# Group 0 of the attention: its four tiles turned by TensorE, its value passes at steps 7 to 10

## The edit

For group 0 alone the exponentials of tile t are written into `pt_raw[:, t]`. At steps 2 to 5 TensorE transposes each tile in eight 128x128 pieces, four to each bank of `value_sums`; ScalarE casts each bank to `pt_high` in the same step, and VectorE subtracts each bank to `pt_low` one step later (steps 3 to 6), after which the next tile may take the bank. The four turns, the moves, the wide casts and the GpSimd differences of group 0 are gone, and its value quarters stand at steps 7 to 10 instead of 11 to 14. The counts of `turned_ready` and `moved` shift by a group. All other groups are as before.

```diff
 LAST_LOW_STEPS = (PAIR + 3, PAIR + 4, PAIR + 5, PAIR + 6, PAIR + 6, PAIR + 6)
+FIRST_TURN_LAG, FIRST_LOW_LAG, FIRST_PV = 2, 3, 7
 BATCH_STATS = BANKS * SIX
...
         moved = [sem(f"moved{a}") for a in range(BLOCKS)]
+        first_turned_ready = sem("first_turned_ready")
+        first_half_ready = sem("first_half_ready")
+        first_part_ready = sem("first_part_ready")
         pt_high_ready = sem("pt_high_ready")
...
             return rows.rearrange("p (a t i) -> p t a i", a=BLOCKS, t=GROUP)
+
+        def first_slice(buffer, t, h):
+
+            tiles = slice(h * GROUP, (h + 1) * GROUP)
+            return buffer[:, 0, :, tiles, t * BLOCK:(t + 1) * BLOCK].rearrange("p a m i -> p m a i")
+
+        def by_block(rows):
+
+            return rows.rearrange("p (m a i) -> p m a i", a=BLOCKS, i=BLOCK)
...
-                    sp.wait_ge(turned_ready, (group + 1) * GROUP)
+                    sp.wait_ge(turned_ready, group * GROUP)
                     sp.sem_inc(sp_waits)
-                after(sp, pt_low_ready, (group - 1) * BLOCKS + a + 1 if not isinstance(group, int) or group else 0)
+                after(sp, pt_low_ready, (group - 1) * BLOCKS + a + 1)
...
-            for g in range(PAIR_GROUPS):
+            for g in range(1, PAIR_GROUPS):
                 moves(g, g % 2)
...
                 moves((PAIRS - 1) * PAIR_GROUPS + g, g % 2)
-            sp.wait_ge(turned_ready, (LAST_GROUP + 1) * GROUP)
+            sp.wait_ge(turned_ready, LAST_GROUP * GROUP)
             for a in range(2):
...
                     event = lagged(pair, j, SLAB_LAG + a)
+                    if isinstance(pair, int) and event == (0, 0):
+                        continue
                     if event and not (last and (event[0] * PAIR_GROUPS + event[1], a) in LAST_LOWS):
...
                 last_group = isinstance(group, int) and group == LAST_GROUP
-                act.wait_ge(moved[a], group * MOVE_COUNT + (16 if last_group else MOVE_COUNT))
+                act.wait_ge(moved[a], (group - 1) * MOVE_COUNT + (16 if last_group else MOVE_COUNT))
                 nc.scalar.copy(pt_high[:, buf, a].rearrange("p m i -> p (m i)"), pt_raw[:, a, :]).then_inc(pt_high_ready, 1)
+
+            def first_high_part(t):
+
+                for h in range(BANKS):
+                    n = t * BANKS + h
+                    act.wait_ge(first_turned_ready, n + 1)
+                    done = nc.scalar.copy(first_slice(pt_high, t, h), by_block(value_sums[h][:, :]))
+                    done.then_inc(first_half_ready, 1)
+                act.wait_ge(first_half_ready, (t + 1) * BANKS)
+                act.sem_inc(pt_high_ready)
...
-                after(act, turned_ready, tile - 1)
+                after(act, turned_ready, tile - 1 - GROUP)
                 s = j % SMALL
                 row, columns = probs[:, j % PROBS, :], scores[j % 2][:, :]
+                if isinstance(tile, int) and tile < GROUP:
+                    row = pt_raw[:, tile, :]
                 if by_quarter:
...
                 batch, parity, r = pair * 2, j // TILES, j % TILES
+                first = isinstance(pair, int) and pair == 0
                 for a in range(BLOCKS):
                     event = lagged(pair, j, SLAB_LAG + a)
-                    if event:
+                    if event and not (first and event == (0, 0)):
                         if last and a == 0 and event == (PAIRS - 1, PAIR_GROUPS - 1):
...
                 exponentials(pair * PAIR + j, j, by_quarter=last and j >= PAIR - GROUP)
+                if first and FIRST_TURN_LAG <= j < FIRST_TURN_LAG + GROUP:
+                    first_high_part(j - FIRST_TURN_LAG)
                 if r in CENTRE_STEPS and not (last and parity):
...
                     for a in range(BLOCKS):
-                        after(dve, moved[a], (group - 1) * MOVE_COUNT)
+                        after(dve, moved[a], (group - 2) * MOVE_COUNT)
                 dve.wait_ge(exp_ready, tile + 1)
-                nc.vector.transpose(by_key_tile(turned[:, buf, :, 0:QUARTER_ROW])[:, :, :, t, :].rearrange("p q m i -> p m q i"),
-                                    probs[:, j % PROBS, :].rearrange("p (m q j) -> p m q j", m=TILES, q=BLOCKS),
-                                    ).then_inc(turned_ready, 1)
+                if not (isinstance(tile, int) and tile < GROUP):
+                    nc.vector.transpose(by_key_tile(turned[:, buf, :, 0:QUARTER_ROW])[:, :, :, t, :].rearrange("p q m i -> p m q i"),
+                                        probs[:, j % PROBS, :].rearrange("p (m q j) -> p m q j", m=TILES, q=BLOCKS),
+                                        ).then_inc(turned_ready, 1)
                 if t == GROUP - 1:
...
+            def first_low_part(t):
+
+                for h in range(BANKS):
+                    n = t * BANKS + h
+                    dve.wait_ge(first_half_ready, n + 1)
+                    done = nc.vector.tensor_tensor(first_slice(pt_low, t, h), by_block(value_sums[h][:, :]),
+                                                   first_slice(pt_high, t, h).bitcast(F32), ALU.subtract)
+                    done.then_inc(first_part_ready, 1)
+                dve.wait_ge(first_part_ready, (t + 1) * BANKS)
+                dve.sem_inc(pt_low_ready)
+
             def step(pair, j, first=False, last=False):
...
                     row_max(pair * PAIR + j, j)
+                if first and FIRST_LOW_LAG <= j < FIRST_LOW_LAG + GROUP:
+                    first_low_part(j - FIRST_LOW_LAG)
                 event = lagged(pair, j, OUT_LAG)
...
                         after(pe, out_ready, group - 1)
+                        if isinstance(group, int) and group == 0:
+                            pe.wait_ge(first_part_ready, GROUP * BANKS)
                     if n == LOW_FROM:
...
-            def step(pair, j, last=False):
+            def first_turn(t):
+
+                pe.wait_ge(exp_ready, t + 1)
+                for h in range(BANKS):
+                    n = t * BANKS + h
+                    after(pe, first_part_ready, n + 1 - BANKS)
+                    for m in range(GROUP):
+                        token = (h * GROUP + m) * P
+                        done = nc.tensor.transpose(value_sums[h][:, m * P:(m + 1) * P], pt_raw[:, t, token:token + P], ident[:, :])
+                    done.then_inc(first_turned_ready, 1)
+
+            def step(pair, j, first=False, last=False):
                 parity, r = j // TILES, j % TILES
                     score_tile(pair * PAIR + j, pair * 2 + parity, j)
+                if first and FIRST_TURN_LAG <= j < FIRST_TURN_LAG + GROUP:
+                    first_turn(j - FIRST_TURN_LAG)
+                if first and FIRST_PV <= j < FIRST_PV + GROUP:
+                    value_quarter(0, 0, 0, j - FIRST_PV)
                 for q in range(GROUP):
                     event = lagged(pair, j, PV_LAG + q)
-                    if event:
+                    if event and not (first and event == (0, 0)):
                         group = event[0] * PAIR_GROUPS + event[1]
...
             for j in range(PAIR):
-                step(0, j)
+                step(0, j, first=True)
             with nc.Fori(1, PAIRS - 1, engines=(mybir.EngineType.PE,), hint_back_edge=True) as pair:
```

## What the kernel has to compute

```python
# x: (32, 128, 32, 32) f32; tokens n = 1024 per batch, channels c = 128
t = (x - mean) * rsqrt(var + EPS)            # mean, var per channel over batches and pixels
t = t * gamma + beta                         # then (B, 1024, 128)
kqv = t @ W_kqv.T + b_kqv
q, k, v = split(kqv, 3)
s = einsum('bnc,bmc->bnm', q, k) / sqrt(128)
o = einsum('bnm,bmc->bnc', softmax(s), v)
o = o @ W_proj.T + b_proj
return o (as B, C, H, W) + x
```

## The kernel as it stood

| | |
|---|---|
| median of 3 runs | 889.57 us (889.02 to 891.64) |
| profiled execution | 889.24 us, span 887.4 us |
| PE busy | 818.3 us (92%) |
| DVE busy | 807.1 us (91%) |
| ACT busy | 706.0 us (80%) |
| POOL busy | 676.3 us (76%) |
| granted TensorE clock | 0.994 of full |
| turns of VectorE (L595) | x256, 1230 ns each |
| row maxima (L584) | x256, 1201 ns each |

### One profiled run, no edit

One profiled execution on the slowest core, in us unless ns is written; L12 is line 12 of the kernel. 1 busy time (PEld: TensorE's weight loads), 2 busy tenths in 40 slices (PEclk: granted clock), 3 DMA queues, 4 the chain that ended last, 5 costly groups with the idle time before them and its releaser, 6 DMA issues.

```text
span 887.4 us, 14611 instructions
## 1 busy us (share of the span) xinstructions
PE 818.3 (92%) x3789; PEld 673.5 (76%) x3789; DVE 807.1 (91%) x910; ACT 706.0 (80%) x1017; POOL 676.3 (76%) x325
## 2 busy tenths in 40 slices
PE   1068999999999999999999999999999999999985
PEld 1046888888888888888888888888777888887874
DVE  7979999999999999999999999999898999999983
ACT  1358888898888888898888888888888888887761
POOL 0006888988888888988888888888788889887860
PEclk9999999999999999999999999999999999999998
DMA  9908788988888888998989889898888898888784
GB/s 362 405 2 196 188 230 229 248 228 224 230 233 222 232 228 232 241 236 218 228 219 240 231 224 232 227 226 223 219 230 226 218 235 225 238 221 220 197 204 144
DMA packets 81630, 199.87 MB, mean 225 GB/s; under 512 B 28112, under 2 KB 28624, under 8 KB 81616
## 3 DMA queue, kind: packets, MB, share of 16 engines
q1 hardware_dynamic: 53424, 150.01, 65.4%
q10 hardware_dynamic: 28192, 49.69, 19.6%
HBM read 48.50 MB, written 16.91 MB: 74 GB/s over the span
## 4 chain that ended last, share of the span: by engine, by line
PE 47%; DVE 17%; issue 10%; DMA 9%; POOL 8%; SPq 7%; ACT 1%; ACTq 0%; DVEq 0%; POOLq 0%
PE value_sums L752 20%; POOL pt_low L279 8%; DMA pt_raw<-turned 7%; SPq L227 7%; PE scores L725 7%; PE scores L726 7%; PE scores L727 7%; DVE neg_max L584 5%; DVE turned L595 5%; PE projected L710 3%; DVE stats L528 3%; DVE value_sums L608 1%; PE projected L703 1%; DMA turned<-in_x 1%; PE projected L704 1%
## 5 line engine op out<-in xcount | busy, mean ns | idle before, releaser
L279 POOL TENSOR_TENSOR pt_low<-pt_raw,pt_high 128x1024 fp32r<-128x1024 f32 x250 | 599.6, 2408 | 122.9 <-ACT pt_high L401 122.1
L412 ACT ACTIVATE probs<-scores,neg_max 128x1024 f32<-128x1024 f32 x256 | 286.0, 1117 | 94.4 <-DVE neg_max L584 92.3
L595 DVE STREAM_TRANSPOSE turned<-probs 128x1024 f32<-128x1024 f32 x256 | 314.8, 1230 | 22.3 <-DMA pt_raw<-turned 20.5
L584 DVE TENSOR_REDUCE neg_max<-scores 128x1 f32<-128x1024 f32 x256 | 307.4, 1201 | 19.0 <-PE scores L727 18.0
L401 ACT CAST pt_high<-pt_raw 128x1024 fp32r<-128x1024 f32 x256 | 266.9, 1043 | 36.6 <-DMA pt_raw<-turned 33.0
L725 PE MATMUL scores<-u_high,y_high 128*128 128x512 f32 x512 | 206.7, 404 | 5.0 <-ACT probs L412 4.1
L726 PE MATMUL scores<-u_low,y_high 128*128 128x512 f32 x512 | 200.4, 391 | 0.0
L727 PE MATMUL scores<-u_high,y_low 128*128 128x512 f32 x512 | 199.8, 390 | 0.0
L752 PE MATMUL value_sums<-pt_high,v_high 128*128 128x512 f32 x512 | 141.0, 399 | 11.0 <-ACT pt_high L401 10.8
L752 PE MATMUL value_sums<-pt_high,v_low 128*128 128x512 f32 x512 | 137.4, 391 | 0.0
L752 PE MATMUL value_sums<-pt_low,v_high 128*128 128x512 f32 x512 | 136.6, 389 | 0.0
(11 more groups left out here) (78 smaller groups left out, 516.2 us busy)
## 6 DMA issues: line engine op xcount, KB each, us to landing
pt_raw<-turned SPq DMA_DIRECT2D x1008, 128.0 KB, 3.3
inv_rows<-inverses ACTq DMA_DIRECT2D x64, 256.0 KB, 4.0
out_dram<-x_in ACTq DMA_DIRECT2D x31, 512.0 KB, 2.8
x_in<-in_x ACTq DMA_DIRECT2D x28, 512.0 KB, 6.9
turned<-in_x SPq DMA_DIRECT2D x27, 512.0 KB, 8.8
x_in<-in_x SPq DMA_DIRECT2D x4, 512.0 KB, 6.1
inverses<-inv_sum ACTq DMA_DIRECT2D x64, 2.0 KB, 2.3
pt_raw<-turned SPq DMA_DIRECT2D x2, 512.0 KB, 8.5
```

Of the source, the lines that this page charges most:

```text
L279: nc.gpsimd.tensor_tensor(slab(pt_low[:, buf, a]), pt_raw[:, a, :], slab(pt_high[:, buf, a]).bitcast(F32), ALU.subtract).then_inc(pt_low_r ...
L412: nc.scalar.activation(row, columns, ACT.Exp, bias=neg_max[:, s:s + 1], scale=1.0, accum_out=row_sum[:, s:s + 1]).then_inc(exp_ready, 1)
L584: nc.vector.tensor_reduce(neg_max[:, j % SMALL:j % SMALL + 1], scores[j % 2][:, :], axis=AX.X, op=ALU.max, negate=True).then_inc(max_ready, 1)
L595: nc.vector.transpose(by_key_tile(turned[:, buf, :, 0:QUARTER_ROW])[:, :, :, t, :].rearrange("p q m i -> p m q i"), probs[:, j % PROBS, :] ...
```

## Measured

Run time went up by 1.2%.

| | before | after |
|---|---|---|
| median | 890.51 us (889.02 to 891.64, 4 runs) | 901.85 us (899.04 to 904.21, 4 runs) |
| ratio to before | | 1.0115, 95% interval 1.0084 to 1.0147 |
| profiled execution | 889.24 us, span 887.4 us | 899.04 us, span 897.2 us |
| TensorE busy in the profile | 818.3 us | 825.6 us |
| mean granted TensorE clock | 0.994 | 0.988 |

The kernel became about 1.1% slower. The profiled execution of after is the fastest of its four, so the two spans show less (9.8 us) than the medians do (11.3 us).

A forecast was written before the change was run, and what follows sets the result against it. TensorE was taken to bound the kernel from the first value passes on, so start-up losses stay: 8.5 + 2.8 - 3.5 = plus 7.5 us or so, 897 us. It predicted 896.5 us, range 891.8 to 900.

The forecast's parts named there:

- the right loop: Steps 3 to 5: maximum, differences, transposes, projection and next scores wait on each other; 5.6 us per step, 16.5 to 17 for three.
- scores at 0.23 us a pass: Loop of steps 3 to 5: six score passes of 0.23 us each, 1.4 us in all.
- the projections at 0.9 or 0.7 us: Loop of steps 3 to 5: the projection ahead of the next scores takes 0.9 or 0.7 us.
- the term forecast at 8.5 us: Tile 3's maximum to tile 6's: 16.5 to 17 us for three steps against 8.0 before, a loss of about 8.5.
- The transposes, 0.11 us each: Loop of steps 3 to 5: four transposes of the second half, 0.11 us each, estimated at 0.45 us.
- Steps 6 to 10, plus 2.5 to 3 us: Last differences and 5.4 us of value passes next to turns still due cost another 2.5 to 3 us.
- Steps 11 to 14, minus 3.5 us: With the quarters gone, VectorE's maxima, turns and differences hold the stretch at 11 us, not 14.4: minus 3.5.
- The 14.4 us of the prediction: Time before the change from tile group 0's first value quarter to group 1's, from which the 3.5 us gain was counted.
- Whatever its start-up wins or loses stays in the end time: From the first value passes on, TensorE is busy 637 of 640 us, so start-up gains or losses remain.
- The way to a faster kernel, TensorE filling its waiting with the earlier quarters: Start-up: loop overlaps more, TensorE fills nearly 8 us, less 3.6 of transposes, near 885.5 us; faster by over 0.3%: 0.09.

## Looking back

### Why the prediction was wrong

It forecast the right direction and the right loop, and fell short of the size: plus 7 us and at most 900, against 901.85, plus 11.3.

**Main cause of the measured outcome: a serial loop in steps 3 to 5, made dearer by a low clock of TensorE.** Group 0's transposes go into the same two banks for every tile, the banks come free when VectorE has subtracted the tile before, and VectorE does that behind the maximum of the current tile, whose scores TensorE must finish first. So the next scores wait for transposes, these for differences, these for the maximum, and that for the scores before. From tile 3's maximum to tile 6's it took 8.0 us before and 21.0 with the change, a loss of 13.0 us: 8.2 are the loop at full clock, 4.75 the clock. With VectorE's differences put ahead of the maximum, and not one instruction more or less, it took 13.3 us, and the kernel was 1.0045 of before (1.0030 to 1.0060) in place of 1.0115 (1.0084 to 1.0147). Of the 7.7 us that this gave back, the clock, which stayed at 1.00, is worth an estimated 4.75 and the shorter loop the 2.9 from 16.2 to 13.3.

**The step that failed: scores at 0.23 us a pass, and the projections at 0.9 or 0.7 us.** The prediction priced the loop with passes read where TensorE ran without pause, at 16.5 to 17 us for three rounds. But the loop makes TensorE wait 2 us in every round, and the granted clock then fell: it was 0.57 in the stretch from 66 to 70 us and 0.66 from 74 to 78. A scores pass took 0.43 us, and the eight projection matmuls of a step 1.50 in place of 0.89. When TensorE was kept at work in the waits by 22 unused matmuls, the clock stayed at 1.00 and the three rounds took 16.23 us, the predicted figure. The wrong clock was worth 20.98 - 16.23 = 4.75 us: the term forecast at 8.5 us measured 13.0, and would have measured 8.2 at full clock. The prediction left out what the waits do to the clock. The Trainium skill, in "TensorE: Matmul & The Clock Gate", Part 1, has it that "the default state is throttled, and activity releases the throttle"; this case's runs agree in that the low level went when work was put in the waits. During the waits themselves the rows still read 1.00.

**The transposes, 0.11 us each: right.** The eight of tile 0 took 0.79 us, from 60.73 to 61.52. Nor do the transposes by themselves bring the slow stretches: with the differences ahead of the maximum they ran in the same number, nothing was put in the waits, and the clock was 1.00 from 60 to 80 us; the longest wait was 1.7 us there and 2.1 with the change. Whether they have a part in it is open: each low stretch came after a wait with transposes behind it, while with the value quarters put back at steps 11 to 14 a wait of 2.56 us with none behind it left the clock at 1.00.

**Steps 6 to 10, plus 2.5 to 3 us: too much.** From tile 6's maximum to tile 10's it took 10.67 us before and 11.72 after: plus 1.05.

**Steps 11 to 14, minus 3.5 us: too much.** From tile 10's maximum to tile 15's it took 15.41 us before and 14.35 after: minus 1.06. The 14.4 us of the prediction were between two value quarters of TensorE, while VectorE's maxima from tile 11 to 15 stood only 12.5 us apart (84.03 and 96.55), as VectorE was still catching up. The gain had to be counted from 12.5 us, down to the 11.4 us that the four steps took with the change, with VectorE busy nearly all the time. (The chain of waits names another bound there, the passage of group 1 through moves and GpSimd, for which TensorE waits 0.83 us before 107.87 us; which of the two ends last is not shown.) With the quarters put back at steps 11 to 14 the kernel lost 1.2 us more up to tile 15, so their early place is worth that much and no more.

**The sum.** Forecast 8.5 + 2.8 - 3.5 = 7.8 us, put at "7.5 or so". Measured up to tile 15: 0.8 from the start before tile 3, 13.0, 1.05, -1.06, together 13.8. The terms of steps 6 to 14 were both more than twice too large, and as they have opposite signs this cost only 0.7 us: that is luck. The first 0.8 is not shown to be an effect of the change: tile 0's maximum started at 55.94 us in one profile of the kernel before and at 56.51 in the other, at 56.72 and 56.20 with the change. Counted from tile 0's maximum, the first scaled group comes 41.8 us later in both profiles of the kernel before and 54.7 and 54.6 in those of the changed one: 12.8 to 13.0 us lost.

**"Whatever its start-up wins or loses stays in the end time": nearly.** The end differs by 9.8 us in each pair of profiles and by 11.3 in the medians. From about 470 to 700 us the kernel before needed 1 to 4 us more for the same 18 groups, in two profiles of each kernel. In three variants of the changed kernel (differences ahead of the maximum, the 22 matmuls, the quarters at steps 11 to 14) these groups took 225.9 to 227.3 us, and 227.1 in the second profile of the kernel before. Of the up to 4 us, 2.7 lie between the two profiles of one kernel. Why the loss shrinks is not shown.

**The way to a faster kernel, TensorE filling its waiting with the earlier quarters**, did not occur: the waiting moved from before the quarters into the loop, where no work was at hand.

### What to carry to other kernels

When work is added at the head of a pipeline, draw for one step what each engine does in order, and look for a buffer that is freed by an engine that must first serve the current step: such a link turns overlapped engines into a chain, and swapping two operations of one engine can be worth more than all the rest of the loss (0.7% here, against the 0.45% that stayed). Price a chain that makes TensorE wait in every round with matmuls at both levels of its clock, not with those of the busy stretch. And measure a gain on the engine that ends last in those steps, not on the distance between two instructions of another.

### What the runs showed of the hardware

- In each of three rounds a wait of TensorE of 2.0 to 2.1 us, with some 5 us of work between them, was followed by 3 to 3.5 us at 1.2 GHz. Waits of 1.7, 1.0 and 1.0 us at the same place, with the other order of VectorE, were not followed by any, and neither was one of 2.56 us later on, with the value quarters at steps 11 to 14. So the length of a wait alone does not tell whether the clock will fall.
- Work whose results nobody uses made the stretch of tiles 3 to 6 faster: 22 matmuls more took 4.75 us off it, and the kernel took 1.0065 of before in place of 1.0115.
- How long the slow passes last at the start differs between executions. After the idle 38 us a pass takes 0.43 us, as at 1.2 GHz later on, though the granted clock reads 1.00 in the rows from 50 to 60 us. In two profiles of the changed kernel this ended at 56.3 and at some 54.8 us, in both of the kernel before with the last pass ahead of the scores. From the start of tile 0's first scores to its maximum it took 1.69 us in both profiles of the kernel before, 2.71 and 2.04 in those of the changed one, and 2.95 in that with the 22 matmuls. "TensorE: Matmul & The Clock Gate" of the Trainium skill, in Part 1, calls the number of such slow matmuls "run-variable"; the two profiles of the changed kernel agree.
